# A graph attention kernel: attention columns copied from PSUM into the neighbour matrices, one-hots built for two groups at a time

### What does this kernel compute?

```python
# layer 0: 8 nearest neighbours by ctx, then 4 blocks on x
p  = leaky_relu(points, 0.01)
g  = group_point(p, idx8)
c  = einsum('oi,bin->bon', w_center[i], p)
gn = einsum('oi,bikn->bokn', w_neighbor[i], g)
points = (c + gn.sum(axis=2)) / 9.0 + points
# layer 1: 30 nearest neighbours
idx = knn(x_loc, 30)
...
h   = ...                          # three small layers on the relative positions
att = softmax(h[..., 0], axis=-1)  # [b, n, 30]
xk  = x.transpose(0, 2, 1)[bidx, idx]
agg = einsum('bnkc,bnk->bnc', xk, att)
return x + agg.transpose(0, 2, 1)
```

### What was edited?

ScalarE copies each bank straight into its columns of the neighbour matrix, with a wait until the matrix is free of its earlier use, and the stores, the loads, the DRAM tensor and the staging tiles are gone. The attention step waits for the copies of its chunk. The one-hots are made for two groups (16 columns) in one instruction, once in each step g from S0 on; the one-hot tiles are twice as large and lie elsewhere in the scratch. The list of small pieces of the network is cut so that it has one entry more, which puts S0 one step later: 16 groups, not 18, are begun before the attention steps.

```diff
-        att_d = nc.dram_tensor("att_d", [CHUNKS, P, NG * HALF], F32, kind="Internal").ap()
...
+        GP = 2 * GN
+        oa = [scratch[:, 512 + 1024 * i:1536 + 1024 * i].bitcast(BF16).rearrange("p (n a) -> p n a", n=GP)
               for i in range(2)]
-        eq = [scratch[:, 2560 + 128 * i:2688 + 128 * i].bitcast(BF16).rearrange("p (n r) -> p n r", n=GN)
+        mv = [scratch[:, 2560 + 1024 * i:3584 + 1024 * i].bitcast(BF16)
+              .rearrange("p (n i r) -> p n i r", n=GP, i=4) for i in range(2)]
+        eq = [scratch[:, 5280 + 256 * i:5536 + 256 * i].bitcast(BF16).rearrange("p (n r) -> p n r", n=GP)
               for i in range(2)]
-        mv = [scratch[:, 2816 + 512 * i:3328 + 512 * i].bitcast(BF16)
-              .rearrange("p (n i r) -> p n i r", n=GN, i=4) for i in range(2)]
...
-        spread_s = [scratch[:, 3840 + 512 * i:4352 + 512 * i] for i in range(2)]
...
-               (24, 25), (26,), (27, 28), (29, 30), (31, 32), (33, 34), (35,), (), (37, 38), (39,), (40,), (41, 42),
+               (24, 25), (26,), (27, 28), (29, 30), (31,), (32, 33), (34,), (35,), (), (37, 38), (39,), (40,), (41, 42),
...
-        FREE_AT = [max(1, 2 * (16 * (ITS - 1) - S0 + 1)), S_END + 1, S_END + 4 * TAIL + 2, S_END + 8 * TAIL + 1]
-        LOAD_AT = {}
-        for c in range(CHUNKS):
-            for j in range(4):
-                q = max(NG * c + QUARTER * (j + 1) + 1, FREE_AT[c] + 2 * j)
-                LOAD_AT.setdefault(min(q, CHUNKS * NG - 1), []).append((c, j))
...
-            def load_attention(c, j):
-                for i in range(2):
-                    sp.wait_ge(s_st[i], 16 * (NG * c + QUARTER * (j + 1)) // 2)
-                if c < 2:
-                    sp.wait_ge(s_m, 2 * CT * (ITS - 1 + c))
-                else:
-                    sp.wait_ge(s_f, CT * (c - 1))
-                cols = slice(QUARTER * HALF * j, QUARTER * HALF * (j + 1))
-                sp.dma_start(att_flat[c % 2][:, cols].bitcast(F32), att_d[c][:, cols]).then_inc(s_back[c], 16)
-
-            for q in range(CHUNKS * NG):
-                sp.wait_ge(s_scc, q + 1)
-                sp.dma_start(att_d[q // NG, :, (q % NG) * HALF:(q % NG + 1) * HALF],
-                             spread_s[q % 2]).then_inc(s_st[q % 2], 16)
-                for c, j in LOAD_AT.get(q, []):
-                    load_attention(c, j)
...
             def spread_out(q):
+                c = q // NG
                 act.wait_ge(s_sc, q + 1)
-                if q >= 2:
-                    act.wait_ge(s_st[q % 2], 16 * (q // 2))
-                act.copy(spread_s[q % 2].rearrange("p (x n) -> p n x", n=GN),
+                if q == 0:
+                    act.wait_ge(s_m, 2 * CT * (ITS - 1))
+                elif q == NG:
+                    act.wait_ge(s_m, 2 * CT * ITS)
+                elif q % NG == 0:
+                    act.wait_ge(s_f, CT * (c - 1))
+                act.copy(att_flat[c % 2][:, (q % NG) * HALF:(q % NG + 1) * HALF].rearrange("p (x n) -> p n x", n=GN),
                          bank[6 + q % 2][:].rearrange("p (n x) -> p n x", n=GN)).then_inc(s_scc, 1)
...
-            def onehots(q):
-                n0 = (q // NG) * P + (q % NG) * GN
-                if q == 0:
+            def onehots(h):
+                n0 = GP * h
+                if h == 0:
                     dve.wait_ge(s_sct, 2)
                     dve.wait_ge(s_iota, 2)
                     dve.wait_ge(s_attq, CHUNKS)
-                if q >= 2:
-                    dve.wait_ge(s_sc, q - 1)
+                    dve.wait_ge(s_p1, 2 * CT * ITS)
+                if h >= 2:
+                    dve.wait_ge(s_sc, 2 * (h - 1))
 
                 def against(out, col, row, m):
                     return dve.tensor_tensor(
                         out.rearrange("p n (x y) -> p n x y", y=2),
-                        col[:, n0:n0 + GN].unsqueeze(2).to_broadcast([P, GN, m // 2, 2]),
-                        row.rearrange("p (x y) -> p x y", y=2).unsqueeze(1).to_broadcast([P, GN, m // 2, 2]),
+                        col[:, n0:n0 + GP].unsqueeze(2).to_broadcast([P, GP, m // 2, 2]),
+                        row.rearrange("p (x y) -> p x y", y=2).unsqueeze(1).to_broadcast([P, GP, m // 2, 2]),
                         ALU.is_equal)
 
-                against(eq[q % 2], rT, iota_k, KP).then_inc(s_eq, 1)
-                against(oa[q % 2], aT, iota_a, P).then_inc(s_oa, 1)
-                dve.wait_ge(s_eq, q + 1)
-                dve.tensor_tensor(mv[q % 2].rearrange("p n i (x y) -> p n i x y", y=2),
-                                  eq[q % 2].rearrange("p n (x y) -> p n x y", y=2).unsqueeze(2)
-                                  .to_broadcast([P, GN, 4, KP // 2, 2]),
-                                  att_q[:, n0:n0 + GN].unsqueeze(3).to_broadcast([P, GN, 4, KP // 2, 2]),
+                against(eq[h % 2], rT, iota_k, KP).then_inc(s_eq, 1)
+                against(oa[h % 2], aT, iota_a, P).then_inc(s_oa, 1)
+                dve.wait_ge(s_eq, h + 1)
+                dve.tensor_tensor(mv[h % 2].rearrange("p n i (x y) -> p n i x y", y=2),
+                                  eq[h % 2].rearrange("p n (x y) -> p n x y", y=2).unsqueeze(2)
+                                  .to_broadcast([P, GP, 4, KP // 2, 2]),
+                                  att_q[:, n0:n0 + GP].unsqueeze(3).to_broadcast([P, GP, 4, KP // 2, 2]),
                                   ALU.mult).then_inc(s_mv, 1)
...
                 if g >= S0:
-                    onehots(2 * (g - S0))
+                    onehots(g - S0)
...
-                    if 16 * it + m >= S0:
-                        onehots(2 * (16 * it + m - S0) + 1)
...
-                    if 16 * it + NT + j >= S0:
-                        onehots(2 * (16 * it + NT + j - S0) + 1)
...
                 for n, q in enumerate(tail_groups(i)):
-                    onehots(q)
+                    if q % 2 == 0:
+                        onehots(q // 2)
...
-                pe.wait_ge(s_oa, q + 1)
-                pe.wait_ge(s_mv, q + 1)
+                pe.wait_ge(s_oa, q // 2 + 1)
+                pe.wait_ge(s_mv, q // 2 + 1)
                 if q == 0:
                     pe.wait_ge(s_attq, CHUNKS)
                 if q >= 2:
                     pe.wait_ge(s_scc, q - 1)
                 for n in range(GN):
                     for i in range(2):
-                        mm = pe.matmul(bank[6 + q % 2][:, n * 2 * KP:(n + 1) * 2 * KP], oa[q % 2][:, n],
-                                       mv[q % 2][:, n, 2 * i:2 * i + 2].rearrange("p h r -> p (h r)"),
+                        m = (q % 2) * GN + n
+                        mm = pe.matmul(bank[6 + q % 2][:, n * 2 * KP:(n + 1) * 2 * KP], oa[q // 2 % 2][:, m],
+                                       mv[q // 2 % 2][:, m, 2 * i:2 * i + 2].rearrange("p h r -> p (h r)"),
                                        start=(i == 0), stop=(i == 1))
...
                 if t == 0:
-                    pe.wait_ge(s_back[c], 16 * 4)
+                    pe.wait_ge(s_scc, NG * (c + 1))
```

More of the change, by code:

```diff
@@ L142, in build @@
             .rearrange("p (n i y) -> p n i y", i=4, y=2)
-        oa = [scratch[:, 1536 + 512 * i:2048 + 512 * i].bitcast(BF16).rearrange("p (n a) -> p n a", n=GN)
+        GP = 2 * GN
+        oa = [scratch[:, 512 + 1024 * i:1536 + 1024 * i].bitcast(BF16).rearrange("p (n a) -> p n a", n=GP)
               for i in range(2)]
-        eq = [scratch[:, 2560 + 128 * i:2688 + 128 * i].bitcast(BF16).rearrange("p (n r) -> p n r", n=GN)
+        mv = [scratch[:, 2560 + 1024 * i:3584 + 1024 * i].bitcast(BF16)
+              .rearrange("p (n i r) -> p n i r", n=GP, i=4) for i in range(2)]
+        eq = [scratch[:, 5280 + 256 * i:5536 + 256 * i].bitcast(BF16).rearrange("p (n r) -> p n r", n=GP)
               for i in range(2)]
-        mv = [scratch[:, 2816 + 512 * i:3328 + 512 * i].bitcast(BF16)
-              .rearrange("p (n i r) -> p n i r", n=GN, i=4) for i in range(2)]
         iota_a = scratch[:, 4992:5056].bitcast(BF16)
         iota_k = scratch[:, 5056:5072].bitcast(BF16)
-        spread_s = [scratch[:, 3840 + 512 * i:4352 + 512 * i] for i in range(2)]
         w_flat = wT[:].rearrange("p h t c -> p (h t c)")
@@ L234, in build @@
         s_attq = sem("att_parts_ready")
-        s_st = [sem(f"spread_stored{i}") for i in range(2)]
-        s_back = [sem(f"attention{c}_loaded") for c in range(CHUNKS)]
         s_oa = sem("a_onehot_ready")
@@ L278, in build @@
         TAIL = 4
-        QUARTER = NG // 4
-        FREE_AT = [max(1, 2 * (16 * (ITS - 1) - S0 + 1)), S_END + 1, S_END + 4 * TAIL + 2, S_END + 8 * TAIL + 1]
-        LOAD_AT = {}
-        for c in range(CHUNKS):
-            for j in range(4):
-                q = max(NG * c + QUARTER * (j + 1) + 1, FREE_AT[c] + 2 * j)
-                LOAD_AT.setdefault(min(q, CHUNKS * NG - 1), []).append((c, j))
         block = st.enter_context(nc.Block())
```

### Where does the old version spend its time?

One profiled execution on the slowest core, in us unless ns is written; L12 is line 12 of the kernel. 1 busy time (PEld: TensorE's weight loads), 2 busy tenths in 40 slices (PEclk: granted clock), 3 DMA queues, 4 the chain that ended last, 5 costly groups with the idle time before them and its releaser, 6 DMA issues.

```text
span 835.8 us, 13373 instructions
## 1 busy us (share of the span) xinstructions
PE 748.1 (90%) x5530; PEld 607.7 (73%) x5530; DVE 660.7 (79%) x1033; ACT 286.0 (34%) x415; POOL 211.6 (25%) x158
## 2 busy tenths in 40 slices
PE   5879899899999999999999977979989869696958
PEld 4678688667788878788788856858868757474746
DVE  5777999499899999999979999797777757484701
ACT  7335553412541212110014324424535534353400
POOL 3124856933203113013103716404600000000000
PEclk9999999899999999999999999999999979898979
DMA  9620002020002002545400000000004646374681
GB/s 358 149 102 1 0 1 102 1 102 0 1 13 90 2 2 73 187 158 174 149 26 1 1 0 1 1 0 1 0 14 140 202 147 229 141 226 165 225 278 51
DMA packets 32699, 73.43 MB, mean 88 GB/s; under 512 B 11392, under 2 KB 11392, under 8 KB 30336
## 3 DMA queue, kind: packets, MB, share of 16 engines
q1 hardware_dynamic: 32496, 70.49, 24.7%
q10 hardware_dynamic: 144, 2.10, 0.7%
HBM read 49.37 MB, written 23.20 MB: 87 GB/s over the span
## 4 chain that ended last, share of the span: by engine, by line
PE 59%; DVE 17%; DMA 10%; ACT 7%; POOL 3%; issue 3%; SPq 0%; ACTq 0%; POOLq 0%; DVEq 0%
PE bank L1434 25%; DMA att_d<-scratch 7%; PE bank L1458 5%; PE bank L1413 4%; PE bank L1415 4%; PE bank L1414 4%; DVE scratch L982 3%; ACT scratch L757 3%; DMA nbr<-att_d 3%; PE bank L1332 3%; PE bank L1333 2%; PE bank L1334 2%; PE bank L1568 2%; DVE pts_l L930 2%; PE bank L1569 2%
## 5 line engine op out<-in xcount | busy, mean ns | idle before, releaser
L1434 PE MATMUL bank<-nbr,pts_l 128*128 128x512 f32 x1024 | 242.7, 395 | 7.9 <-DVE pts_l L930 7.8
L1434 PEld LDWEIGHTS bank<-nbr,pts_l 128*128 128x128 f32 x1024 | 192.5, 190 | 49.4 <-DVE pts_l L930 9.6
L477 POOL TENSOR_TENSOR pts_h<-scratch,pts_h 128x512 fp32r<-128x512 f32 x58 | 85.9, 1486 | 165.6 <-ACT pts_h L672 165.6
L1413 PE MATMUL bank<-wT,pts_h 128*128 128x512 f32 x256 | 106.5, 416 | 14.4 <-DVE pts_l L930 10.3
L757 ACT COPY scratch<-bank 128x512 f32<-128x512 f32 x64 | 70.6, 1127 | 99.2 <-PE bank L1518 61.2
L1414 PE MATMUL bank<-wT,pts_h 128*128 128x512 f32 x256 | 103.1, 403 | 0.0
L1415 PE MATMUL bank<-wT,pts_h 128*128 128x512 f32 x256 | 102.8, 401 | 0.0
L1332 PE MATMUL bank<-pts_h 128*128 128x512 f32 (+2 forms) x192 | 71.9, 374 | 13.9 <-DVE pts_l L829 10.1
L679 ACT CAST pts_l<-bank 128x512 fp32r<-128x512 f32 x64 | 37.2, 586 | 135.6 <-PE bank L1415 135.4
L672 ACT CAST pts_h<-scratch 128x512 fp32r<-128x512 f32 x58 | 35.6, 615 | 130.9 <-DVE scratch L925 127.3
L1413 PEld LDWEIGHTS bank<-wT,pts_h 128*128 128x128 f32 x256 | 50.1, 196 | 29.3 <-DVE pts_l L930 13.4
(11 more groups left out here) (192 smaller groups left out, 1320.2 us busy)
## 6 DMA issues: line engine op xcount, KB each, us to landing
att_d<-scratch SPq DMA_DIRECT2D x64, 256.0 KB, 2.2
nbr<-att_d SPq DMA_DIRECT2D x16, 1024.0 KB, 5.5
more<-a_rows SPq DMA_DIRECT2D x17, 480.0 KB, 4.3
scratch<-a_rows SPq DMA_DIRECT2D x15, 480.0 KB, 4.3
X<-in_ctx SPq DMA_DIRECT2D x12, 512.0 KB, 6.5
out_dram<-X SPq DMA_DIRECT2D x16, 256.0 KB, 5.7
more<-in_ctx SPq DMA_DIRECT2D x4, 512.0 KB, 6.9
scratch<-in_fside_BxSxS SPq DMA_DIRECT2D x2, 1024.0 KB, 12.5
```

The lines of the kernel that those rows point to most:

```text
L477: pool.tensor_tensor(p_l[:, t, hf * HALF:(hf + 1) * HALF], p32(n), p_h[:, t, hf * HALF:(hf + 1) * HALF].bitcast(F32), ALU.subtract).then_i ...
L1413: pe.matmul(bank[g % 3][:], p_h[:, t, cols], wT[:, 0, t, :], start=(t == 0), stop=False)
L1434: mm = pe.matmul(bank[3 + g % 3][:], y[:, m, t * P:(t + 1) * P], nbr[b][:, m, hf * HALF:(hf + 1) * HALF], start=(m == 0 and part_ == 0), s ...
```

### How long did it take before?

| what | value |
|---|---|
| time, median of 3 runs | 839.86 us (838.81 to 840.01) |
| the profiled execution | 837.86 us, span 835.8 us |
| TensorE matmuls busy | 748.1 us (90%) |
| VectorE busy | 660.7 us (79%) |
| ScalarE busy | 286.0 us (34%) |
| DMA moved | 73.43 MB |
| share of the chain that ended last | PE 59%, DVE 17%, DMA 10%, ACT 7% |
| in that chain: att_d<-scratch, nbr<-att_d | 7%, 3% |
| 64 stores att_d<-scratch, issue to landing | 2.2 us each, 256 KB |
| 16 loads nbr<-att_d, issue to landing | 5.5 us each, 1024 KB |
| 64 copies PSUM to scratch (L757) | 70.6 us, 1127 ns each |

### What was expected?

Waits for loads and stores, not compute, were taken to bound the 176 us tail; 95 + 22.6 + 4 + (3 + 4) + 3.2 us made 132, 44 less. Forecast 796.5 us, range 789 to 807.

### What happened to the run time?

The kernel now needs 4.9% less time.

The changed kernel takes 798.85 us, median of four (798.36 to 800.18), the kernel before 839.93 us: a ratio of 0.951, 95% interval 0.950 to 0.953, 41 us less. The profiled execution has a span of 796.9 us, against 835.8: 38.9 us less. The gap to the 41 us is that the profiled execution of the kernel before (837.86 us) was 2 us faster than its median.

The account below looks back on a forecast made before the run.

Parts of the forecast that it names:

- The cause: In the tail after layer 0, TensorE's 30.6 us waits for loads and ScalarE's 35.8 us for stores set the pace, not compute.
- The attention part: The tail of 16 attention steps to the span's end was to take 132 us against 176, so 44 less.
- One group and six attention matmuls: On TensorE in the tail: 1.98 us each time, four per step in 12 steps, 95 us.
- The last four steps with the end: Attention steps without groups: 4 x 24 matmuls at 0.235 us, 22.6 us, then 3.2 us from last result to end.
- VectorE and ScalarE fitted beside it: Per attention step of 7.9 us: ScalarE 4 x 1.12 us of copies, VectorE 6.7 plus 1.4 us; fits, just.
- The first term: VectorE's 6.7 us per attention step, with two-group instructions costing at most twice one group.
- where that part begins: The last work beside layer 0 was taken to end at 659.6 us, making the tail to 835.8 us 176 us long.
- the sum's 792 us: The whole span with the tail at 132 us in place of 176, 44 us less than 835.8.
- ahead of the attention part: Before the tail, a change of a few tenths of a us either way was expected.
- worth little: The merged one-hots, two groups in one VectorE instruction, were expected to bring little alone; no size given.
- strongest way to slower: ScalarE's copy into the fp32r matrix takes 3.4 us, not 1.12; 48 take 163 us, kernel about 855 us; slower 0.02.

### Why was the prediction right, and the steps of it that missed?

It forecast 796.5 us, range 789 to 807, faster with a chance of 0.97; the kernel took 798.85 us against 839.93.

**The cause was right, and is shown.** In the kernel before each chunk of the attention matrix went from PSUM through two staging tiles to DRAM and back. From 660 us to the end TensorE waited 30.6 us for the loads and ScalarE 35.8 us for the stores that freed its tiles. With the direct copy alone, one-hots as before, and the longer list of network pieces that goes with it, the kernel took 796.3 us: 42.9 us less, of which the list gives 3 (by the starts of the steps in a kernel with the list alone). With the merged one-hots alone it took 842.0 us: nothing gained. With the same stores and loads added to the changed kernel, where TensorE waits for none of them, it took 798.3 us, though the DMA engines were 72 to 75% busy: it was the waiting and not the traffic.

**Where the 39 us of the attention part lay** (from the end of layer 0's last aggregation to the end of the span)**.** TensorE's idle time fell from 38.1 to 6.2 us. Work at half clock, 20.35 us of it in the kernel before, fell to 3.4 us, which gives 8.5 us. About 1.5 us go back, most of it for two more groups that lie in this part. The waits thus cost a quarter more than their own length: the granted clock fell to 0.50 (1.2 GHz) in each of the four and stayed there for 4.6 to 6.0 us of the work behind it. With matmuls that nobody reads put into the waits, work at half clock fell to 9.6 us and the time by 3.9 us; the waits that the filler left were 1.2 to 3.3 us long, and two of the four falls of the clock stayed. The Trainium skill, on the page "TensorE: Matmul & The Clock Gate", section "HAM oscillation — how this bites in real kernels", describes the same: a DMA wait sends the clock to half, and the next burst starts slow. The trace agrees: all four falls come with the waits for the loads. That page counts the loss as all of the time at the low clock times a half; an estimate by it is 17 us of 34.2. The trace shows 10.2, as TensorE had only 20.35 us of work in that time, and the measured figure is the one used here.

**The attention part was sized right: 132 us forecast, 132.5 measured.** One group and six attention matmuls were to take 1.98 us, read from an undisturbed stretch, and twelve steps of them with the turns (transposes) of the features X and the chunk changes 103 us; the three chunks took 35.7, 34.2 and 32.5 us, 102.4 together. The last four steps with the end were to take 25.8 us and took 26.1. VectorE and ScalarE fitted beside it, as forecast. For VectorE the forecast's own sum did not say so: 6.7 and 1.4 us are 8.1, more than the step of 7.9 us that it called a fit. The first term was an upper bound; in the second chunk VectorE was busy 26.3 us over four steps, 6.6 us a step, and a step took 8.55 us.

**The step that missed: where that part begins.** The prediction put the end of the work beside layer 0 at 659.6 us, from the chain of waits, and so a saving of 44 us. That entry of the chain, the last before the stores, is a copy of ScalarE, behind which the chain goes on through the stores while TensorE still works for layer 0. TensorE's last aggregation starts at 660.4 us in the kernel before and has ended by 664.4. The part was 171.4 us long and not 176, and the saving 38.9. This is 4.8 us, nearly all of the way from the sum's 792 us to the measured span of 796.9.

**A term that was too small: ahead of the attention part.** "A few tenths either way" was forecast, and the 128 steps of layer 0, from step 1 to 127, are 1.5 us shorter. The longer list of network pieces gives 3.0 us there (with the list alone in the kernel before: 499.2 to 496.2 us from step 1 to step 127; as a whole that kernel took 847.5 us, as its attention part, with the loads still there, was 11 us longer). Of these 2.0 us lie in steps 101 to 106, where the list spreads VectorE's work differently. There TensorE waited 1.85 us for VectorE in the kernel before, and the clock fell to 0.50 for the next 3.4 us of its work, an estimated loss of 1.7 us. All four traced kernels with the short list show this fall and none of the four with the longer one does; that the spread of the work brings it is argued, not tried apart. The rest comes behind step 106, where the spread matmuls start one step later. The merged one-hots take 1.3 us back: the first spread matmul comes 2.8 us after the one-hots begin, as it needs two groups of them, where it came after 1.6 us with one. The prediction held merging to be worth little; in truth it costs. Without it the kernel is 2 to 2.5 us faster (796.3 us against 798.3 and 798.9). A second part of that cost, 1.5 us in the first chunk, goes with a dip of the clock to 0.50 for 3.4 us, which the kernels with the direct copy show with merging and not without. With merging put into the kernel before, a dip of 3.4 us is added too, behind the first one-hots, and the eight steps ahead of the last of layer 0 take 44.9 us where they took 42.0. Why merging brings these dips was not tried.

**The forecast's strongest way to slower did not come.** It needed the copy to take 3.4 us when written as fp32r into the matrix, a size that no run shows for it; it took 1122 ns, against 1127 ns before.

**How the two costs of the DRAM way divide.** With four staging tiles in place of two and nothing else the kernel took 828.6 us, 10.6 less: this was the stores' part. A store alone landed in about 2.0 us, and one behind a 1 MB load on the same queue in 4 to 6 us by the chain of waits, so ScalarE stood still after each load. The Trainium skill, on the page "DMA: Bandwidth & Descriptors", section "Anatomy of one DMA — SWDGE (gpsimd) path", fits a DMA that GpSimd issues as about 2.0 us of fixed cost and its bytes at 436 GB/s. An estimate by that fit for 256 KB is 2.6 us. The stores here are issued by SyncE, and those that nothing stood before took 1.99 us with their data, so the page's fit is too long for them and the measured time holds. Of the other 32 us, 3 came with the network's list and the rest when the matrix no longer went through DRAM.

### What carries over to other kernels?

The copy that was staged through DRAM only to be rearranged cost its latency at the hand-overs here, and not its bandwidth; if the engine that empties PSUM can write the final place at the same price, give it that place and wait for the last copy. Price a removed wait together with the clock behind it: here 32 us of idle time brought a loss of 8.5 us at the half clock with them. And before taking the start of a stage from the chain of waits, look up when the stage's own engine ends the work before, as the chain can leave that engine earlier.

### What did the runs show of the hardware that was not expected?

- 32.6 MB of DMA traffic at about 250 GB/s beside the matmuls, copies and one-hots cost nothing that can be seen: a chunk took 34.2 us with and without it.
- The copy of a 128x512 bank in an order with strides takes the same as fp32r into the matrix (1122 ns) and as f32 into scratch (1127 ns).
- An instruction of twice the elements took 1.22 us where the single one took 0.68 us, so merging saves 0.14 us for two, and it delays what waits for the first half.
